# Reloading the context into SBUF: four pieces on one DMA queue, each behind its own part of the last projection

**Profiler page.** How to read it: one execution, slowest core, us unless ns; L and a number is a source line. 1 busy time by engine, 2 the same in 40 slices (tenths; PEclk the granted TensorE clock), 3 DMA queues, 4 the chain that set the end, 5 groups by cost and what they waited for, 6 DMA issues and landing times. The chain is left out here.

```text
span 4021.3 us, 50729 instructions; the slowest of 8 cores (3984.6 to 4021.3 us)
## 1 busy us (share of the span) xinstructions
PE 3425.4 (85%) x17444; PEld 1679.6 (42%) x17444; DVE 1019.8 (25%) x2164; ACT 1103.9 (27%) x2035; POOL 533.1 (13%) x677
## 2 busy tenths in 40 slices
PE   3748888887989888888798888888983999999998
PEld 2523444444444444444444444444441444444443
DVE  5621222222122222222312222222221122121211
ACT  3710243234153234323415323422350000000000
POOL 2300011011010001000101001100010222121212
PEclk7769989998988898999898999889886999999999
DMA  6612011102010201110201020111035535444442
GB/s 190 189 33 64 27 50 51 45 30 71 24 51 30 69 27 50 51 45 30 71 24 51 30 69 27 51 50 45 29 108 186 167 126 166 127 159 134 152 141 84
DMA packets 368660, 313.90 MB, mean 78 GB/s; under 512 B 10008, under 2 KB 337952, under 8 KB 359456
## 3 DMA queue, kind: packets, MB, share of 16 engines
q1 hardware_dynamic: 352512, 251.94, 21.6%
q10 hardware_dynamic: 15904, 58.73, 3.7%
HBM read 260.31 MB, written 50.33 MB: 77 GB/s over the span
## 5 line engine op out<-in xcount | busy, mean ns | idle before, releaser
L538 PE MATMUL ps_main<-big,wb 128*128 128x512 bf16 x6144 | 1374.5, 387 | 29.6 <-ACT qk_raw L553 18.7
L538 PEld LDWEIGHTS ps_main<-big,wb 128*128 128x128 bf16 x6144 | 608.0, 99 | 781.9 <-issue 89.0
L772 ACT ACTIVATE pT<-ps_main,sml 128x1024 bf16<-128x1024 f32 (+1 forms) x640 | 672.3, 1075 | 274.9 <-PE ps_main L749 219.3
L783 POOL TENSOR_TENSOR pT<-pT,cm_b 128x128 bf16<-128x128 bf16 x512 | 263.1, 538 | 2543.4 <-ACT pT L772 2542.4
L808 PE MATMUL ps_ctx<-vT_b,pT 128*128 128x129 bf16 x4352 | 459.2, 250 | 122.6 <-POOL pT L783 59.7
L808 PEld LDWEIGHTS ps_ctx<-vT_b,pT 128*128 128x128 bf16 x4352 | 356.8, 113 | 363.7 <-issue 303.6
L749 PE MATMUL ps_main<-q_b,k_b 128*128 128x512 bf16 x1280 | 456.7, 443 | 55.2 <-ACT qk_raw L553 29.9
L962 PE MATMUL ps_W<-big,wb 128*128 128x512 bf16 x2048 | 446.1, 380 | 0.0
L962 PE MATMUL ps_B<-big,wb 128*128 128x512 bf16 x2048 | 444.6, 379 | 0.0
L553 ACT CAST qk_raw<-ps_main 128x512 bf16<-128x512 f32 x160 | 85.2, 592 | 1209.8 <-PE ps_main L538 1209.8
L990 POOL TENSOR_TENSOR outb<-outb,xTb 128x512 f32<-128x512 f32 x128 | 210.8, 1677 | 789.2 <-DVE outb L977 789.2
(11 more groups left out here) (106 smaller groups left out, 1288.5 us busy)
## 6 DMA issues: line engine op xcount, KB each, us to landing
stB<-wqT SPq DMA_DIRECT2D x64, 1024.0 KB, 6.1
stB<-woT SPq DMA_DIRECT2D x34, 1024.0 KB, 6.2
xTb<-xT SPq DMA_DIRECT2D x32, 1024.0 KB, 9.1
outT<-outb ACTq DMA_DIRECT2D x32, 1024.0 KB, 9.2
stA<-woT SPq DMA_DIRECT2D x30, 1024.0 KB, 7.8
stB<-wkT SPq DMA_DIRECT2D x16, 1024.0 KB, 5.5
stB<-wvT SPq DMA_DIRECT2D x16, 1024.0 KB, 5.6
ctxs<-ctst ACTq DMA_DIRECT2D x64, 256.0 KB, 3.2
```

Source lines behind the costliest of these rows:

```text
L538: e.matmul(psm[:, tc * 512:(tc + 1) * 512], wb[:, c * 128:(c + 1) * 128], big[:, c * T + tc * 512:c * T + tc * 512 + 512], start=st, stop=sp),
L772: e.activation(pT[:, sc * 1024 + t0:sc * 1024 + nn * 512], psm[:, hf * 1024 + t0:hf * 1024 + nn * 512], AF.Exp, bias=ns.sml[:, 54:55], sca ...
L783: e.tensor_tensor(pT[:, o:o + 128], pT[:, o:o + 128], ns.cm_b[:], ALU.mult),
```

**Starting point.**

| What | Value |
|---|---|
| median of 3 runs | 4023.31 us (4007.31 to 4023.95) |
| the profiled execution's own time | 4022.88 us |
| its span on the slowest core (core 7) | 4021.3 us |
| spans of the 8 cores | 3984.6 to 4021.3 us |
| mean granted TensorE clock of the 8 cores | 0.910 to 0.919 |
| PE busy | 3425.4 us (85%) |
| DVE, ACT, POOL busy | 1019.8, 1103.9, 533.1 us |
| the chain that ended last | PE ps_W L962 11%, PE ps_B L962 11% |
| waits of phase 3's first matmul (L934) for the cast of bcat (L899) | 63.4 us, once |

**Computes.**

```python
xn = _layernorm(x, axis=-1)                 # x: (8, 2048, 4096), one batch element per core
# attention: 32 query heads in 8 groups, head size 128, rotary embedding, causal
q, k, v = xn @ Wq.T, xn @ Wk.T, xn @ Wv.T   # 32, 8 and 8 heads of 128
q = q * cos + _rotate_half(q) * sin         # k likewise
scores = einsum('bhgtd,bhkd->bhgtk', q, k) / sqrt(128)   # causal mask
ctx = einsum('bhgtk,bhkd->bhgtd', softmax(scores), v)
s = ctx.reshape(b, t, 4096) @ Wo.T
# gate
scores = 8 * softmax(xn @ Wr.T + br)
low = einsum('bsd,hrd->bshr', xn, A)
g = silu(2 * einsum('bshr,hor,bsh->bso', low, B, scores))
return x + s * g
```

**Change tried.** The four pieces are all issued on the sync queue; before, the second and fourth were on the scalar queue, where they stand behind the last head's exponentials. And each piece no longer waits for the end of the last projection but for the last matmul of it that reads that piece's chunks: the matmuls of chunks 7, 15, 22 and 30 in the second half of the projection now raise the semaphore (before, only that of chunk 31 did), and piece k waits for the k-th of them.

```diff
-    def proj(wb_, nout, conv_val, extra=(), tcs=None):
+    def proj(wb_, nout, conv_val, extra=(), tcs=None, gates=None):
...
+                gate = gates is not None and tc == tcs[-1] and c in gates
                 lastv = p.op("tensor", lambda e, c=c, tc=tc, wb=wb_,
...
-                             inc=(S_T if (c == NEC - 1 and tc == tcs[-1]) else None))
+                             inc=(S_T if (gate or (c == NEC - 1 and tc == tcs[-1]))
+                                  else None))
+                if gate:
+                    ns.proj_gate[c] = lastv
...
+            final_g = (h == HKV - 1 and g == GQ - 1)
+            lasthh = 1 if h_tcs[1] else 0
+            NSg = HKV * GQ
+            bndg = [round(i * (NSg - 1) / 4) for i in range(5)]
+            ns.gate_chunks = [min(bndg[k + 1] - 1, NEC - 1) for k in range(4)]
...
-                tqp = proj(ns.wb[wq_buf[(h, g)]], T, wq_c[(h, g)], tcs=tcs)
+                gts = set(ns.gate_chunks) if (final_g and hh == lasthh) else None
+                tqp = proj(ns.wb[wq_buf[(h, g)]], T, wq_c[(h, g)], tcs=tcs,
+                           gates=gts)
...
-    peng = ["sync", "scalar", "sync", "scalar"]
...
-        w = [(ns.D_OUT, ns.strip_prev, True), (S_T, ns.last_proj)]
-        v = p.op(peng[k], lambda e, o=cdst, i=csrc: e.dma_start(out=o, in_=i),
+        w = [(ns.D_OUT, ns.strip_prev, True),
+             (S_T, ns.proj_gate[ns.gate_chunks[k]])]
+        v = p.op("sync", lambda e, o=cdst, i=csrc: e.dma_start(out=o, in_=i),
                  waits=w, inc=psem[k], inck=16)
```

More of the change, by code:

```diff
@@ L516, in emit_phase2 @@
          waits=list(ns.xnT_done2), inc=S_G)
+    ns.proj_gate = {}
     qkraw_free = [0, 0]
```

**Effect.** The edit hardly moved the run time (-0.41%).

The kernel after takes 4009.04 us (median of 26 runs) against 4024.05 us of before (26 runs). The ratio is 0.9959, with a 95% interval of 0.9944 to 0.9974: 0.41% or some 16 us faster, between 10 and 23 us. The profiled execution took 4002.38 us, with spans of 3966.7 to 4000.5 us on the eight cores. The mean granted clock is 0.913 to 0.921.

A forecast was written before the change was run, and what follows sets the result against it. The prediction took the serial sync-queue chain of woT loads, last ctxs slice and bcat to bound the kernel. 22 us gained less about 8 lost, some 14 us net, gave 4009 us, range 3996 to 4024 us.

The forecast's parts named there:

- The limit: Handover to the output stage: a serial sync-queue chain to bcat's cast sets the end; TensorE idles 63.4 us.
- The term gained: Second woT cast, which waited 28.1 us beside two pieces of big: about 21 us removed, 22 us with later casts.
- The term added: First woT load, now behind four pieces instead of two: lands 6 to 12 us after VectorE is ready, about 8 lost.
- The sum: Chain before the output stage: 22 us gained less about 8 lost, some 14 us net, if nothing else moves.
- The other side: Output stage: TensorE's clock granted 3% lower after a shorter rest costs 28 us, giving 4037 us; loss over 0.5%: chance 0.06.

**Why the prediction was right.**

The main cause: before the change, two reads of 4 MiB each of the context into `big`, issued on the scalar queue at the end of the last head, ran beside the second 1 MiB load of Wo's weights, and held its cast for 28 to 36 us on the eight cores (mean 30.7); with these two reads left out it waited 6.0 to 9.2 us (mean 7.5). TensorE's first matmul of the output stage waits at the end of that serial chain of loads, so each microsecond of it was one of the kernel. The change moves these reads ahead of the weight loads and under the last head's work. TensorE's pause fell from 65.6 to 48.7 us, and the kernel from 4024.05 to 4009.04 us, ratio 0.9959 (0.9944 to 0.9974).

- **The limit.** The prediction said that the pause before the output stage is set by a chain of four weight loads, a last context strip and two loads of bcat (the gate's weights) on the sync queue, and that what the chain gains the kernel gains. Shown: the waits of the weight casts fell by 16.9 us, the pause by 16.8, and the output stage kept its 939 us.
- **The term gained.** About 21 us at the second cast, about 22 with the later ones, was forecast from core 7. Measured over the eight cores it was 23.6 us at the second cast (30.7 to 7.1) and 1.0 at the two behind it; the contention cost more on other cores than on core 7. With those two reads left out of the old kernel the pause fell by 23.6 us.
- **The term added.** The forecast was that the first weight load now stands behind four reads instead of two and makes its cast 6 to 12 us late. It waited 5.6 to 9.6 us on the eight cores, mean 7.6, which is the 8 of the sum: 17.3 MB took 51.6 to 55.5 us, mean 53.9, the lower end of the 53 to 59 forecast. Added from 2973 us, those 53 to 59 us make 7 to 13 us late, so the stated 6 to 12 hold a slip of 1 us. The lower bound of 53 has no row behind it; the rate of the stretch with the two reads and the second load, 9.7 MB in 29.3 us, would make it 52.
- **The sum.** 14 us net was forecast, and 16.8 us of pause came; the interval of the time, 10 to 23 us, holds both. That the forecast time of 4009 us is the measured median to the microsecond is luck: single executions of either kernel spread by more than that, and the term gained was sized by one core, whose second cast waited 28.1 us where the mean is 30.7.
- **The other side.** A lower granted clock in the output stage after a shorter rest would have cost 28 us at 3%. It did not come: the granted clock over that stage is 0.99 in both kernels.
- **What the prediction left unsaid.** It gave the two parts of the change, one queue and early gates, no shares. They can't be added. With the gates alone the pause stayed at 65.9 us; with the queue alone it was 61.5, because the wait only moved from the second weight cast (about 30 us) to the first (18.8 to 23.3 us); with both it was 48.7.
- **Why the load was held so long.** "Its load shared the DMA engines" was as far as the prediction went. The share was by packets, not by bytes: while both queues had work, 346 packets of about 0.5 KB moved in 4 us beside 348 of about 4 KB, and the load with them got an eighth of the bytes. It also was not held by standing behind the reads in order, since its packets moved all through the stretch. That shorter reads or longer rows of the load would change this wasn't tried; the counts are what speaks for it.

What stays open: placing the first weight load ahead of the four reads shortened the pause by another 5.4 us, to 43.3, but its ratio to the kernel before, 0.9959 (0.9924 to 0.9994), can't be told from that of the change.

**What to carry to other kernels.**

Before a large transfer is put beside a small one on another queue, compare the packet sizes of the two: if both queues progress packet for packet, a chain of small, serial loads with short rows stands still until the large one is through. Place such bulk where the chain is not waiting, on the same queue ahead of it if need be, and start it early enough to be through by the time the chain begins; here each half of that was worth 0 to 4 us alone and both together 17, with the chain's first load still some 8 us late. For an effect of 0.4%, read the one wait that is meant to shrink on all the cores; it told kernels apart whose times could not be, though each wait here is from one execution of a kernel.

**What the runs showed of the hardware.**

- One load of 1 MiB in 512-byte rows took 27.9 and 35.8 us beside 8.4 MB on the other queue; without those 8.4 MB its cast waited 6.0 to 9.2 us on the eight cores.
- The sync queue was held while it issued reads of 4 MiB. The instructions and their lengths, kernel after, core 2, the pieces' line (durations in ns, start us):

```profile
L870 SPq DMA_DIRECT2D big<-ctxs x4: 359/2892/11512, 2964.9 to 2976.9; - x4
```

Four issues took from 2964.9 to 2988.5 us, the longest 11.5 us, though an issue with nothing ahead takes 0.36 us. So the weight load behind them was issued 13.7 us after the projection's end at 2974.8 us. That this cost nothing here, as the load would have stood behind the same bytes in any case, is argued and was not tried.
